# A spectral convolution fused with a patch-wise one on one core: w1 in small pieces, modes combined per image pair, masked columns left out, output rows behind every second unit

## The chip, the core and the metric

The kernel runs on one core of a Trainium2 chip, in float32. Its five engines have instruction streams of their own: TensorE (PE, with its weight loads as PEld), VectorE (DVE), ScalarE (ACT), GpSimd (POOL) and SyncE (SP, which only issues DMAs here). They meet at semaphores. Sixteen DMA engines move data between main memory and the on-chip SBUF; each DMA of this kernel is spread over all of them. PE adds into PSUM banks. The metric is the device time of one execution in microseconds (us), as the median of several runs; less is better.

## The reference

Two layers. The first takes x (16 images, 64 channels, 128 x 128), keeps its 20 x 20 lowest modes of a Hartley transform, mixes the 64 channels mode by mode with w1, transforms back, smooths the result along all four axes and multiplies it by a mask over the columns:

```python
x_ht = dht_2d(x)
out_ht = out_ht.at[:, :, :M1, :M2].set(compl_mul2d(x_ht[:, :, :M1, :M2], w1))
y = dht_2d(out_ht) / (H * W)
y = gaussian_smoothing_4d(y)
mask = (jnp.abs(jnp.fft.fftfreq(W)) <= 0.25).astype(y.dtype)
y = y * mask
```

compl_mul2d multiplies x's modes and the modes at the negated frequencies (_neg_k) with w1 and with its negated modes. The mask leaves columns 0 to 32 and 96 to 127. The second layer is a 1x1 convolution to 256 channels, a filter on the 8 x 8 Fourier coefficients of each patch, a 7 x 7 depthwise convolution, gelu, and a 1x1 convolution back to 64 channels:

```python
x = conv1x1(y, w_in) + b_in
xf = jnp.fft.rfft2(patches(x)) * fft_filter
x = unpatch(jnp.fft.irfft2(xf, s=(8, 8)))
x = gelu(depthwise7x7(x, w_dw) + b_dw)
return conv1x1(x, w_out) + b_out
```

## The kernel before

It runs six stages one after the other; each ends before the next begins, apart from some loads.

**operators** builds, for each of the 256 channels, the matrix that takes a patch's 64 coefficients through filter and depthwise convolution; one half of these tables (op1) is stored to main memory (op_scratch) while analyse already runs.

**analyse** takes x in 64 loads of 1 MB (n = 0 to 63), each 128 partitions, into seven buffers that lie in the tiles region and padded; load_x (L519) waits until PE has read the buffer's last content. For each n, PE transforms the rows (L433 into col_ps), DVE turns the result (turn_cols, L483), PE transforms the columns for two n together (L443), and DVE keeps the modes (keep_modes, L493). Eight n make an image pair: PE folds its modes (L453) and ACT copies them into raw, which is a part of the tile pair (L473). At the end DVE waits for all raw copies and combines each mode with the one at the negated frequency, for all 16 images at once: four additions (L507), one for each kind of index, because index 0 stays where it is, and one scaling (L511). SP's queue carries everything that is loaded: x, the stores of op1 between them, and at n = 32, once op1 is stored and its place in region is free, the two halves of w1 in two DMAs of 64 partitions x 12800 words (L411). mix starts when SP has seen w1 land and the engines are through.

**mix** is a hardware loop over the modes (PE L571), then DVE adds up (L605). **smooth** loads the 64 x 96 table sm_c (L626), clears its other half (POOL L630), and PE smooths over the channels (L640) into the tile padded.

**coefs** makes, for four quads of images and five groups g of columns (20 steps k), the patch coefficients. A step's groups of columns: live(k) lists the patch columns of 8 image columns in it, two of them in four of the groups. In group 2 there is one only, live(k) == [4], and the mask leaves one of its eight columns. The step has up to four blocks (pair of images, patch column s). PE fills, at a step's first block, the b banks of step k + 1 (L780, transform over rows) and the a banks of step k + 2 (L774, transform over columns), then does the block's c matmuls (L800). ACT copies the a banks to half_sum and the b banks to y (L820). DVE and ACT empty the c banks into the store buffers st[0] and st[1], one for each image pair of the quad (L862, L831); POOL writes bias terms (L873, L876). Each half has one buffer only, so what writes it in step k + 1 waits for the store of step k (SP, L755, 4 MB each).

**conv** runs 8 image pairs x 4 quarters q x 16 units u of four channels. SP loads the coefficients xs and the tables op for two units together, seven buffers deep (L956, L959). ACT and POOL make shifted copies (xsh, L1047 and L1049); PE applies the tables (L1014, L1016) into z_ps; ACT applies gelu into zs (L1070); DVE turns zs into zt in nine pieces for each half of a quarter (L1102), called "a" for the second half of the quarter before and "b" for the first half of this one. With zt turned, PE makes the eight output rows of the quarter before, out_row(i, q, j), behind units 4 to 11 (ROW_AT = 4), and DVE adds each to image (keep_row, L1121, L1119 in q = 1). The string ORDER[u] is DVE's order: a, b, or r for a row. out_row j needs the pieces a0 to a(j + 1); piece b(p) waits for row p, whose place in zt it takes. ACT waits at u = 0 for the last b of the quarter before and at u = 8 for the last a. POOL stores finished rows in the next pair's first units, one at every second unit from unit 8 on (L1188).

```python
ROW_AT = 4
ORDER = {0: "aa", 1: "aa", 2: "aa", 3: "a", 4: "ra", 5: "ra", 6: "r", 7: "r", 8: "rb", 9: "rb", 10: "rb", 11: "rb",
         12: "bb", 13: "bb", 14: "b", 15: ""}
```

## Time and profile before

| | |
|---|---|
| median of three runs | 2726.03 us (2725.37 to 2733.38) |
| the profiled execution itself | 2725.97 us |
| its span | 2724.2 us |
| busy in the span | PE 2546.3 (93%), DVE 1389.6 (51%), ACT 1531.1 (56%), POOL 669.5 (25%) |
| analyse | about 140 to 400 us |
| mix and smooth | to 478 us |
| coefs | to 1041 us |
| conv | 1049 to 2724 us |

The profile is one execution; times are microseconds from the start of its span. A row of the timeline gives the start of a run of like instructions, how long it lasts, the engine, the line, what is written from what, and in brackets how long the engine had been idle and what ended that. PE's share is an average: in analyse PE waits, in coefs and conv it hardly does. The chain that ended last in the span is mostly PE's work in conv.

### The profile page before, as it was taken

Reading aid. Unit: us, or ns where it says so; the run is one execution under the profiler, and the core shown is the slowest. Engines: PE = TensorE matmul, PEld = TensorE weight load, DVE = VectorE, ACT = ScalarE, POOL = GpSimd, SP = SyncE. Lnnn points to the kernel's source line nnn. Section 1 sums busy time; section 2 is a strip of 40 time slices with the busy share of each in tenths; the row PEclk is TensorE's granted clock in tenths of the full one; section 3 lists DMA queues with packets and bytes.
Section 4 is the critical chain, followed back from the end, with each engine's and each line's share of the span. In section 5 each row is a group of like instructions: output and inputs, shape, how many; then the busy total and the mean of one; then the engine's idle time right before and its main releaser. Section 6 shows DMA issues by size and latency. Waiting matters only on the chain.

```text
span 2724.2 us, 77554 instructions
## 1 busy us (share of the span) xinstructions
PE 2546.3 (93%) x33348; PEld 1965.1 (72%) x33348; DVE 1389.6 (51%) x1810; ACT 1531.1 (56%) x3176; POOL 669.5 (25%) x713
## 2 busy tenths in 40 slices
PE   8986778899999986999999999999999999999997
PEld 6422238677877876877877877877877877887784
DVE  7343465455564542555455555555545545545555
ACT  0400013455555545766766766766766766776673
POOL 0000001143544453223222222222222222222220
PEclk9998886899999998999999999999999999999998
DMA  3489950177778788657766767857856866866764
GB/s 101 185 305 305 325 171 1 75 324 335 326 318 337 305 371 273 198 176 234 259 189 228 266 184 228 269 182 228 269 185 225 270 189 223 269 193 221 248 198 177
DMA packets 494199, 637.49 MB, mean 234 GB/s; under 512 B 13207, under 2 KB 407170, under 8 KB 474882
## 3 DMA queue, kind: packets, MB, share of 16 engines
q1 hardware_dynamic: 485198, 570.45, 62.2%
q0 software_dynamic: 8672, 62.20, 5.8%
q8 instruction: 262, 4.29, 0.6%
q14 instruction: 67, 0.55, 0.1%
HBM read 380.68 MB, written 251.92 MB: 232 GB/s over the span
## 4 chain that ended last, share of the span: by engine, by line
PE 58%; DMA 3%; DVE 0%; issue 0%; POOL 0%; SPq 0%; ACT 0%; DVEq 0%; ACTq 0%; POOLq 0%
PE z_ps L1014 30%; PE z_ps L1016 15%; PE out_ps L993 13%; DMA op<-op_scratch 3%; POOL xsh L1049 0%; PE z_ps L993 0%; DVE zt L1102 0%; DVE image L1121 0%; SPq L956 0%; ACT zs L1070 0%; PE out_ps L1029 0%; DVEq L913 0%; ACT mid L1079 0%; ACTq L913 0%; DVE mid_out L1146 0%
## 5 line engine op out<-in xcount | busy, mean ns | idle before, releaser
L1014 PE MATMUL z_ps<-xsh,op 128*64 128x180 f32 x8192 | 1308.4, 317 | 32.7 <-POOL xsh L1049 32.1
L1014 PEld LDWEIGHTS z_ps<-xsh,op 128*64 128x64 f32 x8192 | 1095.5, 136 | 217.5 <-issue 170.2
L1016 PE MATMUL z_ps<-xs,op 128*64 128x160 f32 x8192 | 1238.6, 309 | 0.0
L1070 ACT ACTIVATE zs<-z_ps,bdw_all 128x198 f32<-128x198 f32 x2048 | 780.2, 439 | 448.2 <-PE z_ps L1016 407.8
L1016 PEld LDWEIGHTS z_ps<-xs,op 128*64 128x64 f32 x8192 | 909.8, 136 | 0.1
L1049 POOL COPY xsh<-xs 64x640 f32<-64x640 f32 x512 | 368.1, 721 | 1227.5 <-PE z_ps L1016 740.2
L1102 DVE STREAM_TRANSPOSE zt<-zs 128x704 f32<-128x704 f32 x576 | 480.9, 882 | 168.3 <-ACT zs L1070 141.7
L1121 DVE TENSOR_TENSOR image<-out_ps,image 128x704 f32<-128x704 f32 x376 | 292.3, 819 | 459.3 <-PE out_ps L993 459.3
L1047 ACT COPY xsh<-xs 64x640 f32<-64x640 f32 x512 | 371.4, 725 | 64.7 <-DMA op<-op_scratch 52.7
L993 PE MATMUL out_ps<-zt,wout_at 32*64 32x352 f32 x8064 | 364.0, 468 | 7.1 <-DVE image L1121 4.5
L862 DVE TENSOR_TENSOR coef_st<-c_ps,bias_f 128x512 f32<-128x512 f32 x360 | 232.5, 687 | 262.1 <-PE c_ps L800 234.8
L876 POOL TENSOR_TENSOR coef_st<-coef_st,bias_f 128x1536 f32<-128x1536 f32 x72 | 207.9, 2887 | 316.3 <-ACT coef_st L831 316.3
L800 PE MATMUL c_ps<-win_t,y 64*128 64x256 f32 x2304 | 258.2, 382 | 10.7 <-DVE coef_st L862 10.7
L800 PEld LDWEIGHTS c_ps<-win_t,y 64*128 64x128 f32 x2304 | 224.3, 189 | 44.6 <-DVE coef_st L862 12.3
L993 PEld LDWEIGHTS out_ps<-zt,wout_at 32*64 32x64 f32 x8064 | 149.8, 131 | 132.4 <-issue 41.1
L831 ACT COPY coef_st<-c_ps 128x512 f32<-128x512 f32 x216 | 133.2, 621 | 118.5 <-PE c_ps L800 100.3
L1119 DVE TENSOR_SCALAR image<-out_ps,bout 128x704 f32<-128x704 f32 (+1 forms) x128 | 107.2, 879 | 163.1 <-PE out_ps L993 163.1
L483 DVE STREAM_TRANSPOSE turned_cols<-col_ps 128x512 f32<-128x512 f32 x128 | 83.8, 693 | 177.7 <-PE col_ps L433 177.7
L774 PE MATMUL ab_ps<-now,cols_sb 100*32 100x256 f32 x2304 | 133.9, 386 | 13.6 <-DVE now L848 13.3
L473 ACT COPY pair<-raw_ps 64x400 f32<-64x400 f32 x16 | 7.9, 495 | 237.7 <-PE raw_ps L453 237.7
L780 PEld LDWEIGHTS ab_ps<-rows_sb,half_sum 128*128 128x128 f32 x1152 | 132.6, 191 | 6.4 <-issue 6.0
L780 PE MATMUL ab_ps<-rows_sb,half_sum 128*128 128x128 f32 x1152 | 136.2, 279 | 0.0
(94 smaller groups left out, 1232.1 us busy)
## 6 DMA issues: line engine op xcount, KB each, us to landing
coef_scratch<-coef_st SPq DMA_DIRECT2D x40, 4096.0 KB, 13.2
xs<-coef_scratch SPq DMA_DIRECT2D x256, 640.0 KB, 4.8
op<-op_scratch SPq DMA_DIRECT2D x256, 512.0 KB, 5.9
out<-image POOLq DMA_DIRECT2D x56, 1024.0 KB, 8.0
region<-in_x SPq DMA_DIRECT2D x36, 1024.0 KB, 12.1
padded<-in_x SPq DMA_DIRECT2D x28, 1024.0 KB, 11.9
op_scratch<-region SPq DMA_DIRECT2D x16, 512.0 KB, 11.4
out<-image SPq DMA_DIRECT2D x8, 1024.0 KB, 6.7
```

Of the source, the lines that this page charges most:

```text
L780: mm = nc.tensor.matmul(ab_ps[at % AB][:, i * H:(i + 1) * H], half_sum[step % 2][:, 4 * w4 + i, 128 * pair:128 * (pair + 1)], rows_sb[:], ...
L800: mm = nc.tensor.matmul(c_ps[r % CR][b][:, jj, :], y[k % 2][rows, pair, s, 2 * j:2 * j + 2].rearrange("i r x y -> i (r x y)"), win_t[rows, ...
L862: nc.vector.tensor_tensor(st[pair][:, b, :, s, 2 * jp:2 * jp + 2], c_ps[r % CR][b][:].rearrange("p j c -> p c j"), bias.broadcast_to([128, ...
L876: nc.gpsimd.tensor_tensor(part, part, bias.broadcast_to([128, C, 6]), ALU.add).then_inc(biased, 1)
L993: mm = nc.tensor.matmul(into[b * CI:(b + 1) * CI, bank, 0:4 * ROW].rearrange("o (y t x) -> o y t x", y=4, t=NT), wout_at[32 * r:32 * (r + ...
L1014: nc.tensor.matmul(tile[0:PF, :, ts, :], op[k][:, side, at, :], xsh[unit % SR][:, :, :, c].rearrange("p b g s j -> p b g (s j)"), start=si ...
L1016: mm = nc.tensor.matmul(tile[PF:128, :, ts, 0:NJ], op[k][:, side, at, :], xs[k][:, :, :, at], start=side == 0, stop=side == 1, skip_group_ ...
L1047: copy(moved[0:PF, :, :, 1:JR], nat[PF:128]).then_inc(up_done, 1)
L1049: copy(moved[PF:128, :, :, 0:NJ], nat[0:PF]).then_inc(down_done, 1)
L1070: nc.scalar.activation(zs[u // (UNITS // 2)][:, (u * CB + c) % 32 // 2, :, c % 2], z_ps[bank % 4][:, c % 2 * NCOL:(c % 2 + 1) * NCOL], ACT ...
L1102: nc.vector.transpose(zt[:, m, :, p, :], zs[m][:].rearrange("p c (t j) e -> p t j c e", j=JR)[:, :, p]).then_inc(turned, 1)
L1121: nc.vector.tensor_tensor(had[:, :, :, dst], rows[:, :, :, src], had[:, :, :, dst], ALU.add).then_inc(done, 1)
```

## The change

**w1.** SP issues it in 32 pieces of 64 partitions x 800 words, two (one for each half) behind each load of x from n = 32 to 47.

**Modes.** DVE's combine(p) handles one image pair, 5 instructions on runs of two images. For the pairs 0 to 6 it stands behind turn_cols of the seventh n of the next pair; only the last pair's stands at the end.

**Smoothing table.** sm_c is loaded by SP behind the last x, and its other half cleared by POOL, both inside analyse; smooth issues no load.

**Masked columns.** In group 2 (edge), the a fill is one bank with one column instead of four banks with eight, and the b fill two banks of one matmul instead of four of four. ACT copies the b result into column 0 of a tile of its own, y_edge, whose other columns POOL clears once at the start; the c matmuls read y_edge there.

**Rows.** The eight output rows stand behind units 1, 3, 5, 7, 9, 11, 12 and 14, and DVE's ORDER is written anew.

```diff
@@ analyse, SP
-                    for h in range(2):
-                        sp.dma_start(w1[h * CI:(h + 1) * CI], a["w1"][:, h * CI // 2:(h + 1) * CI // 2].rearrange("i o u v -> i o (u v)"))\
-                          .then_inc(w1_in, 16)
-            sp.wait_ge(w1_in, 32)
+                if STEPS // 2 <= n < STEPS // 2 + PIECES:
+                    for h in range(2):
+                        first, of = (n - STEPS // 2) * CI // 2 // PIECES, CI // 2 // PIECES
+                        sp.dma_start(w1[h * CI:(h + 1) * CI, first:first + of],
+                                     a["w1"][:, h * CI // 2 + first:h * CI // 2 + first + of].rearrange("i o u v -> i o (u v)")).then_inc(w1_in, 16)
             sp.wait_ge(op0_stored, 16)
+            sp.dma_start(sm_c[0:CI, :], a["sm_c"]).then_inc(smc_in, 16)
+            sp.wait_ge(w1_in, 32 * PIECES)
@@ analyse, POOL
+            nc.gpsimd.memset(sm_c[CI:128, :], 0.0).then_inc(smc_zero, 1)
@@ analyse, DVE
+            def combine(p):
+                dve.wait_ge(raw_kept, 2 * (p + 1))
+                two = slice(2 * p, 2 * p + 2)
+                zero, rest, back = slice(0, 1), slice(1, MODES), slice(MODES - 1, 0, -1)
+                for u, nu in ((zero, zero), (rest, back)):
+                    for v, nv in ((zero, zero), (rest, back)):
+                        nc.vector.tensor_tensor(pair[:, u, v, 0, two], raw[:, nu, nv, two], raw[:, u, v, two], ALU.add).then_inc(combined, 1)
+                dve.wait_ge(combined, 4 * (p + 1))
+                both = raw[:, :, :, two].rearrange("i u v b -> i (u v) b")
+                nc.vector.scalar_tensor_tensor(both, both, -2.0, pair[:, :, :, 0, two].rearrange("i u v b -> i (u v) b"), ALU.mult, ALU.add)
             for n in range(STEPS):
                 turn_cols(n)
                 if n % 2 and n >= 3:
                     keep_modes(n // 2 - 1)
+                if n % (2 * NL) == 6 and n > 2 * NL:
+                    combine(n // (2 * NL) - 1)
             keep_modes(GROUPS - 1)
-            dve.wait_ge(raw_kept, B)
...
+            combine(B // 2 - 1)
@@ coefs
+    def edge(k):
+        return live(k) == [4]
+    def first_banks(k):
+        return 1 if edge(k) else 4 * len(live(k))
+    def second_banks(k):
+        return 2 if edge(k) else 4 * len(live(k))
@@ coefs, PE
-                        for i in range(2):
+                        for i in range(1 if edge(step) else 2):
...
-                        pair, w4 = m // (2 * len(live(step))), m % (2 * len(live(step)))
-                        pe.wait_ge(ab_kept, place[first_bank(step, 2 * w4 + 1)] + 1)
-                        for i in range(4):
+                        of = second_banks(step) // 2
+                        pair, w4 = m // of, m % of
+                        pe.wait_ge(ab_kept, place[first_bank(step, 0 if edge(step) else 2 * w4 + 1)] + 1)
+                        for i in range(1 if edge(step) else 4):
...
+                    pixels = y_edge[:, pair] if edge(k) else y[k % 2][:, pair, s]
@@ coefs, ACT
+                    if kind == "a" and edge(step):
+                        dst, src = half_sum[step % 2][:, 0, :], src[:, 0:4 * CI]
...
+                    elif edge(step):
+                        if m == 0:
+                            act.wait_ge(edge_zero, 1)
+                            if step >= 2:
+                                act.wait_ge(c_done, ITEMS * before[step - 1])
+                        dst = y_edge[:, m, :, 0, :]
+                        src = src[:, 0:H].rearrange("p (r y) -> p r y", y=P)
@@ coefs, POOL
+            nc.gpsimd.memset(y_edge[:], 0.0).then_inc(edge_zero, 1)
@@ conv
-    ROW_AT = 4
...
+    ROWS_AT = (1, 3, 5, 7, 9, 11, 12, 14)
+    ORDER = {0: "aa", 1: "ra", 2: "a", 3: "ra", 4: "a", 5: "ra", 6: "a", 7: "ra", 8: "bb", 9: "rb", 10: "b", 11: "rb",
+             12: "rb", 13: "b", 14: "rb", 15: "b"}
@@ conv, PE
-                        if 0 <= u - ROW_AT < NJ and not (first and q == 0):
-                            out_row(i, q, u - ROW_AT)
+                        if u in ROWS_AT and not (first and q == 0):
+                            out_row(i, q, ROWS_AT.index(u))
```

SP in analyse, around the first of w1, before: L406 stores op1, L519 loads x and L411 is w1.

```order
L406 DMA op_scratch<-region 128x1024
L519 DMA padded<-in_x 128x8x256
L519 DMA region<-in_x 128x8x256 x4
L519 DMA padded<-in_x 128x8x256 x3
L519 DMA region<-in_x 128x8x256 x2
L411 DMA region<-in_w 64x12800 x2
L519 DMA region<-in_x 128x8x256 x2
L519 DMA padded<-in_x 128x8x256 x3
```

And now (L528 loads x, L414 is w1):

```order
L528 DMA padded<-in_x 128x8x256 x3
L528 DMA region<-in_x 128x8x256 x2
L414 DMA region<-in_w 64x800 x2
L528 DMA region<-in_x 128x8x256
L414 DMA region<-in_w 64x800 x2
L528 DMA region<-in_x 128x8x256
```

The two large loads of w1 have become sixteen pairs of small ones, one behind each x.

ACT in coefs, from the start of the first quad, before: L820 empties a banks to half_sum and b banks to y, L831 copies c banks to the store buffer.

```order
L820 COPY half_sum<-ab_ps 128x512 x16
L820 COPY y<-ab_ps 128x4x16x8 x16
L820 COPY half_sum<-ab_ps 128x512 x4
L831 COPY coef_st<-c_ps_1 128x256x2 x12
L820 COPY y<-ab_ps 128x4x16x8 x4
L820 COPY half_sum<-ab_ps 128x512 x8
```

And now (L841 for L820, L852 for L831):

```order
L841 COPY half_sum<-ab_ps 128x512 x16
L841 COPY y<-ab_ps 128x4x16x8 x16
L841 COPY half_sum<-ab_ps 128x256
L852 COPY coef_st<-c_ps_1 128x256x2 x12
L841 COPY y_edge<-ab_ps 128x16x8 x2
L841 COPY half_sum<-ab_ps 128x512 x8
```

The edge step's four a copies have become one of half the size, and its four b copies two small ones into y_edge; PE's fills for that step go from 32 to 4 and from 16 to 2 matmuls of the program, each of which the trace lists twice.

DVE in conv, over the end of one quarter and the start of the next, before: L1102 turns a piece, L1121 keeps a row (two instructions).

```order
L1121 TENSOR_TENSOR image<-out_ps,image 128x16x44
L1121 TENSOR_TENSOR image<-out_ps,image 128x16x36
L1102 STREAM_TRANSPOSE zt<-zs 128x22x32 x13
L1121 TENSOR_TENSOR image<-out_ps,image 128x16x44
L1121 TENSOR_TENSOR image<-out_ps,image 128x16x36
L1102 STREAM_TRANSPOSE zt<-zs 128x22x32
```

And now (L1124 and L1143):

```order
L1143 TENSOR_TENSOR image<-out_ps,image 128x16x44
L1143 TENSOR_TENSOR image<-out_ps,image 128x16x36
L1124 STREAM_TRANSPOSE zt<-zs 128x22x32 x4
L1143 TENSOR_TENSOR image<-out_ps,image 128x16x44
L1143 TENSOR_TENSOR image<-out_ps,image 128x16x36
L1124 STREAM_TRANSPOSE zt<-zs 128x22x32 x2
```

Thirteen pieces stood between the last row of one quarter and the first of the next; now it is four, and the rest stand between the rows.

## Rows read from the trace of the kernel before

**Rows 1.** Busy by stretch: from:to, us, five engines, PEclk, DMA share, GB/s.

```profile
525.00:1030.00 505.00, 489.59 (x5312) 396.52 (x5308) 271.17 (x384) 281.29 (x469) 237.27 (x88) 0.99 0.78 326
1049.00:2724.00 1675.00, 1643.95 (x24582) 1330.07 (x24578) 871.37 (x1090) 1151.83 (x2561) 402.58 (x584) 0.99 0.69 222
```

**Rows 2.** Same view, 10 us of analyse after w1 has landed.

```profile
290.00:300.00 10.00, 10.00 (x104) 4.76 (x100) 5.27 (x9) 0.98 (x2) 0.00 (x0) 1.00 1.09 348
```

**Rows 3.** Timeline of SP around op1 and w1: start, us, operation.

```profile
202.74 0.44 SPq L519 DMA_DIRECT2D padded<-in_x  x1
...
206.76 0.44 SPq L519 DMA_DIRECT2D padded<-in_x  x1
...
239.82 3.58 SPq L411 DMA_DIRECT2D region<-in_w  x2
```

**Rows 4.** Landing times of the two w1 loads, line L411.

```profile
DMA to landing us min/median/max: 26.5/33.0/39.5
```

**Rows 5.** Timeline of PE in analyse, idle time and releaser in brackets.

```profile
285.12 5.53 PE L433 MATMUL col_ps<-region,basis_h_sb 64*64 64x512 f32 x32 [29.15 <-DMA region<-in_x]
```

**Rows 6.** Timeline of all engines from analyse into mix.

```profile
385.49 7.02 DVE L507 TENSOR_TENSOR pair<-pair 64x16 f32<-64x16 f32 x4 [3.13 <-ACT pair L473]
392.54 6.82 DVE L511 SCALAR_TENSOR_TENSOR pair<-pair 64x6400 f32<-64x6400 f32 x1
```

**Rows 7.** Groups by line, analyse: busy, mean ns, then idle before and releaser.

```profile
L483 DVE STREAM_TRANSPOSE turned_cols<-col_ps 128x512 f32<-128x512 f32 x128 | 83.8, 693 | 177.7 <-PE col_ps L433 177.7
```

**Rows 8.** Busy by stretch, before mix and in mix; third from the end: PEclk.

```profile
387.90:399.60 11.70, 0.00 (x0) 0.00 (x0) 11.42 (x2) 0.00 (x0) 0.00 (x0) 0.50 0.00 0
399.60:444.20 44.60, 42.88 (x800) 42.77 (x800) 31.76 (x58) 26.04 (x20) 15.18 (x20) 0.50 0.00 1
```

**Rows 9.** Timeline of all engines from mix into smooth.

```profile
445.25 7.02 DVE L605 TENSOR_TENSOR pair<-pair 64x16 f32<-64x16 f32 x4
...
454.65 5.52 PE L640 MATMUL chan_ps<-sm_c_sb,pair 128*100 128x96 f32 x31 [10.46 <-DMA sm_c_sb<-in_sm_c]
```

**Rows 10.** Timeline of PE in coefs, fills of one edge step.

```profile
650.79 3.71 PE L774 MATMUL ab_ps<-now,cols_sb 100*32 100x256 f32 x64
...
668.44 3.88 PE L780 MATMUL ab_ps<-rows_sb,half_sum 128*128 128x128 f32 x32
```

**Rows 11.** Timeline of SP in coefs, first store of a step's pair.

```profile
664.46 50.75 SPq L755 DMA_DIRECT2D coef_scratch<-coef_st  x5
```

**Rows 12.** Line L755, the store issued second in that pair.

```profile
L755 SPq DMA_DIRECT2D coef_scratch<-coef_st x1: 359/359/359, 671.3 to 671.3; - x1
...
DMA to landing us min/median/max: 16.1/16.1/16.1
```

**Rows 13.** Timeline of DVE where the next step first writes st[1].

```profile
687.41 1.28 DVE L862 TENSOR_TENSOR coef_st<-c_ps,bias_f 128x512 f32<-128x512 f32 x2
```

**Rows 14.** Chain that ended last, in conv: start, us, what.

```profile
1126.05 1.37 PE out_ps L993 x32
...
1130.01 1.37 PE out_ps L993 x32
...
1153.48 1.37 PE out_ps L993 x32
...
1286.34 1.37 PE out_ps L993 x32
...
1293.19 9.48 DMA op<-op_scratch
...
1311.30 1.37 PE out_ps L993 x32
```

**Rows 15.** Waits of PE in conv: waiting and awaited, us, times, longest.

```profile
PE z_ps L1014 <- POOL xsh L1049: 9.3, 9, 3.7
```

**Rows 16.** Busy by stretch, some units of conv without rows.

```profile
1709.20:1714.30 5.10, 5.10 (x70) 4.82 (x68) 4.17 (x6) 4.59 (x12) 1.94 (x3) 1.00 1.01 360
```

**Rows 17.** Timeline of DVE at the start of a quarter.

```profile
1142.12 5.67 DVE L1102 STREAM_TRANSPOSE zt<-zs 128x704 f32<-128x704 f32 x7 [4.18 <-ACT zs L1070]
```

More of the change, by code:

```diff
@@ L183, in build @@
                 operators(nc, a, op_d, dc_d, region, xin, x_in, op0_stored, win_t, wout_t, wout_at, bias_f, bdw, bdw_all, bout)
-                with nc.sbuf_tensor("pair", [128, MODES, MODES, 2, B], F32) as pair:
+                smc_in, smc_zero = (ctx.enter_context(nc.semaphore(n)) for n in ("smc_in", "smc_zero"))
+                with nc.sbuf_tensor("pair", [128, MODES, MODES, 2, B], F32) as pair, nc.sbuf_tensor("sm_c_sb", [128, NFAST], F32) as sm_c:
                     w1 = region[:, 0:CI // 2 * NM].rearrange("i (o m) -> i o m", m=NM)
-                    analyse(nc, a, pair, w1, xin, region, op_d, x_in, op0_stored, ctx)
+                    analyse(nc, a, pair, sm_c, w1, xin, region, op_d, x_in, op0_stored, smc_in, smc_zero, ctx)
                     mix(nc, pair[0:CI], w1)
-                    smooth(nc, a, pair, padded)
+                    smooth(nc, pair, sm_c, smc_in, smc_zero, padded)
             coefs(nc, a, gauss, padded, win_t, bias_f, coef_d)
@@ L347, in _, with analyse @@
                                         lam[:], ALU.mult).then_inc(op_kept, 1)
-def analyse(nc, a, pair, w1, xin, region, op_d, x_in, op0_stored, ctx):
+def analyse(nc, a, pair, sm_c, w1, xin, region, op_d, x_in, op0_stored, smc_in, smc_zero, ctx):
     CS = 16
@@ L500, in _ @@
                     keep_modes(n // 2 - 1)
+                if n % (2 * NL) == 6 and n > 2 * NL:
+                    combine(n // (2 * NL) - 1)
             keep_modes(GROUPS - 1)
-            dve.wait_ge(raw_kept, B)
-            zero, rest, back = slice(0, 1), slice(1, MODES), slice(MODES - 1, 0, -1)
-            for u, nu in ((zero, zero), (rest, back)):
-                for v, nv in ((zero, zero), (rest, back)):
-                    last = nc.vector.tensor_tensor(pair[:, u, v, 0, :], raw[:, nu, nv, :], raw[:, u, v, :], ALU.add)
-            last.then_inc(combined, 1)
-            dve.wait_ge(combined, 1)
-            nc.vector.scalar_tensor_tensor(raw.rearrange("i u v b -> i (u v) b"), raw.rearrange("i u v b -> i (u v) b"), -2.0,
-                                           pair[:, :, :, 0, :].rearrange("i u v b -> i (u v) b"), ALU.mult, ALU.add)
+            combine(B // 2 - 1)
 def load_x(sp, a, xin, x_in, n):
@@ L605, in _, with smooth @@
                     nc.vector.tensor_tensor(pair[:, u, v, 0, :], pair[:, u, v, 0, :], pair[:, nu, nv, 1, :], ALU.add)
-def smooth(nc, a, pair, padded):
+def smooth(nc, pair, sm_c, smc_in, smc_zero, padded):
     with ExitStack() as ctx:
@@ L622, in smooth @@
         block = ctx.enter_context(nc.Block())
-        @block.sync
-        def _(sp):
-            sp.dma_start(sm_c[0:CI, :], a["sm_c"]).then_inc(smc_in, 16)
-        @block.gpsimd
-        def _(pool):
-            nc.gpsimd.memset(sm_c[CI:128, :], 0.0).then_inc(smc_zero, 1)
         @block.tensor
```

25 lines of the change are left out of this document (11 added, 14 removed).

## The prediction

> **What bounds the kernel now.** The busy time by stretch comes first. In coefs PE works 489.6 of 505.0 us and in conv 1644.0 of 1675.0, both at the full granted clock [rows 1]: there, time is won by taking PE work away (only part 4 does) or by closing PE's few waits (part 5). Analyse is the other way round: PE waits for x and the DMA engines are always taken, 348 GB/s at a share of 1.09 in a stretch where x alone is loaded [rows 2]. Between analyse and coefs nothing overlaps, so DVE's tail ahead of mix and the table that smooth waits for count in full. The timelines of the five places that the diff touches give the prices, and the chain and the waits of conv what is late there. The five parts lie in five stretches one after the other; their gains add.
>
> **1. w1 in 32 pieces: DMA only.** Both loads were issued at 239.82, the second about 3 us after the first, within the 3.58 of the row [rows 3]. They landed 26.5 and 39.5 us after issue [rows 4], at 266.3 and 282.3. So the second 3.28 MB (64 partitions x 12800 words) took 16.0 us, 205 GB/s, where x's rate of 348 makes it 9.4. PE stood idle 29.15 us until the next piece of x [rows 5]. The same bytes still pass; what can change is w1's rate. Each piece still fills 64 partitions, and the pieces for the two halves stand next to each other and to x in the queue. If the 16 engines run in step, each piece goes at 205 GB/s and nothing is gained; if they are so far out of step that one half's piece always runs beside other work, both reach x's rate and 2 x (16.0 - 9.4) = 13.2 is gained. No row is nearer to one end, so I take the middle, **6.6**, and keep 0 and 13.2.
>
> The Trainium skill ("SBUF — State Buffer", section "Door 1") says that 64 partitions reach only half of the 16 ports; the 205 beside 348 agrees, and by this rule the sum would be without part 1's gain.
>
> More and smaller transfers need not cost by themselves: with a 0.5 MB store of op1 between them, loads of x were issued 4.02 us apart [rows 3], against 1.05 MB / 348 = 3.01 alone, so such a store cost 1.0 us, which is its bytes.
>
> **2. Modes combined per pair.** The tail is 7.02 us for four additions over 6400 elements in all and 6.82 for the scaling over 6400 [rows 6], 385.49 to 399.36, or 1.066 ns an element. After, only the last pair's 800 elements are left: 0.85 + about 0.6 for four instructions, 0.95 for the scaling, 0.1 between them, 2.5 in all. Gain 13.87 - 2.5 = **11.3**. The operands are now runs of two elements; were each element twice as dear, 8.9 would be left, so the bounds are 8.9 and 11.5; I take the single price, since it is the price of DVE's rows. The seven other combines sit behind turn_cols on DVE, and the next turn_cols queues behind them; it has room, because DVE waited 177.7 us for PE there, over 64 steps 2.8 each [rows 7], and turn_cols' result is wanted only for every second x. Mix does not gain a faster clock: it was half (1.2 GHz) already at 387.9 and all through mix [rows 8], and mix would now begin after 388.
>
> **3. Smoothing table.** DVE's last addition of mix ends at 445.25 + 7.02 = 452.27, and PE starts smooth at 454.65, waiting for sm_c [rows 9]. With the table long there, all but about 0.3 of 2.38 goes: **2.1**. The extra DMA and the memset on POOL hide behind the last x loads.
>
> **4. Masked columns.** Once in each of four quads, the edge group's a fill is 64 matmuls in 3.71 us and its b fill 32 in 3.88 [rows 10]. After: 8 x 58 ns = 0.46 and 4 x 121 = 0.49, each with 0.25 for the banks' hand-over; PE loses 3.0 and 3.1 in two steps that follow each other, 6.1 x 4 = 24.4. But the stores stand close behind. A step's pair of stores begins at 664.46 [rows 11]; the second, issued at 671.3, lands 16.1 later [rows 12], at 687.4. DVE first writes that half of the buffer in the next step with the second of the two instructions of [rows 13], at 688.0: a slack of 0.6. The first shortened step comes 3.0 earlier, so DVE, ACT and soon PE stall 2.4 there and it keeps 0.6. In the second, the first half's store was issued 3.0 earlier too, which DVE's later stall doesn't touch, so the pair lands about 3.0 earlier and the 3.0 to 3.1 is kept. So 3.6 a quad, **14.4**. Bounds: 8 (2.0 a quad, if the second step keeps little more than half) and 24 (stores that start earlier also end faster).
>
> **5. Rows behind every second unit.** A unit with a row takes 3.95 (1126.05 to 1130.01); from the eighth row to the next quarter's first are 23.47, that is 3.95 and eight units of 2.44; a row costs 1.51 wherever it stands [rows 14]. So a quarter stays at 8 x 3.95 + 8 x 2.44 = 51.1, and PE's work is the same. What can go are waits for loads. From 1286.34 to 1311.30 the same stretch took 24.96, 1.49 more, and the chain has 9.48 us of the load of op in it [rows 14]. POOL's copy, which passes these waits on, held PE nine times, 9.3 us in all [rows 15]. They fall in the units without rows, where two units and thus a load take 4.88 while POOL's stores run: the DMA engines were at 1.01 and 360 GB/s there [rows 16]. With a row in one of two units a load comes every 6.39; load (1.18 MB) and store (1.05 MB) make 349 GB/s, which just fits. I take **9**, bounds 0 and 12 (a little more than 9.3, since smaller stalls outside the row exist as well).
>
> **The sum**: 6.6 + 11.3 + 2.1 + 14.4 + 9 = 43.4, against the profiled execution's 2725.97, which is the median (2726.03) within 0.1: **2682.6**.
>
> **The rivals.** *B, everything lands*: w1 at x's rate and stores that don't bind; 13.2 + 11.3 + 2.1 + 24.4 + 9 = 60.0, so 2666. For it: the engines need be out of step by only one piece, 1.0 us at 205 GB/s; against: the 0.6 of slack. *C, w1 gains nothing*: 36.8, so 2689. For it: the pieces still fill 64 partitions, which 205 GB/s belongs to. *E, the second-order gains fail*: loads still collide (part 5 gives 0), coefs keeps 8, w1 gains 0; 11.3 + 2.1 + 8 = 21.4, so 2705; with one of the three 2695. For it: 349 GB/s is all that x's stretch moved. *D, slower*: out_row 0 now stands behind unit 1 on PE and needs the transposes of pieces 0 and 1, which need the last gelu of the quarter before. A quarter begins four units of 2.44 after the last row, at 1130.01 + 1.51 + 9.76 = 1141.3; DVE's first transpose begins at 1142.12 and seven take 5.67 [rows 17], so two end at 1143.7. PE comes to row 0 after two units, at 1146.2: a margin of 2.4. Beyond it every us costs 31 (all quarters with rows), and part 5's gain is gone; from 34.4 / 31 = 1.1 us beyond, 3.5 late in all, the whole change is slower; with 2 us beyond, 2726 + 62 - 34 = 2754. Also possible there: ACT waits at unit 8 for the ninth transpose, by my count about 1 us, which the four banks of z absorb. Against it: the margin, and the same transposes and gelus have less to do at once.
>
> A price per transfer would end on that side too: the Trainium skill ("DMA: Bandwidth & Descriptors", section "Anatomy of one DMA") gives about 2.0 us fixed for one DMA; by that as an estimate 30 more in the queue would add 60 us, 2743. The op1 stores of [rows 3] show none of it, so I give it no more than 1 in 100, within D.
>
> **How the numbers follow.** Forecast 0.53, B 0.15, C 0.15, E 0.10, D 0.04; 0.03 for a change that comes out within 0.3% (8 us, about what a measurement tells from no change), by several of E's failures and a small wait. Faster by over 0.3%: 0.93; within: 0.03; slower: 0.04. The range reaches to B's time and below it by the unknown ends (2660) and up to E's (2705).
>
> **What the profile after would show.** (1) No idle of PE near 29 us in analyse; the last x lands 6.6 earlier; if PE's work of analyse ends when it did, C. (2) Only about 2.5 us of DVE between the last raw copy and mix. (3) Smooth starting 0.3 behind DVE's last addition. (4) a and b fills of 8 and 4 matmuls, and in the next step DVE, or ACT and PE, waiting for a store, about 2.4 once a quad; no such wait means B's end, one in each of both steps the lower bound. (5) Quarters of 51.1 to 51.2 us with no wait for POOL's copy; a wait of out_row for the transposes in unit 1 means D. Wrong altogether would be the forecast if the stretches did not add: if an earlier end of coefs met the first loads of conv later.

## The result, and the profile after

The changed kernel takes 2703.61 us as the median of four runs (2700.36 to 2709.86), the kernel before, in the runs beside it, 2729.65: a ratio of 0.9902, 95% interval 0.9883 to 0.992. That is faster by about 1%, inside the range that was given, but by some 21 to 26 us where 43 were forecast. The profiled execution went from a span of 2724.2 to one of 2703.4, by 20.8 us. The page after:

```profile
span 2703.4 us, 76919 instructions
...
PE 2535.5 (94%) x33012; PEld 1949.3 (72%) x33012; DVE 1398.6 (52%) x1845; ACT 1505.3 (56%) x3156; POOL 671.6 (25%) x714
```

The stages still follow one another, so the two traces can be laid side by side, mark by mark. Every mark is the start (or the end) of a row shown here or ahead of the prediction, or of the row that answers to it in another trace.

| stretch, from mark to mark | before | after | change | forecast |
|---|---|---|---|---|
| span's start to SP's first issue of w1 | 239.82 | 238.02 | -1.8 | 0 |
| to SP's issue of the last x | 124.8 | 139.8 | +15.0 | -6.6 |
| to DVE's first addition of the (last) combine | 20.9 | 23.3 | +2.4 | 0 |
| to the first copy of mix | 14.3 | 2.6 | -11.7 | -11.3 |
| mix, to DVE's last additions | 45.5 | 45.5 | 0.0 | 0 |
| to PE's first matmul of smooth | 9.4 | 7.5 | -1.9 | -2.1 |
| smooth, to the first a fill of coefs | 35.5 | 37.1 | +1.6 | 0 |
| coefs, to the end of PE's last c matmul | 535.4 | 523.3 | -12.1 | -14.4 |
| to the first matmul of conv | 22.8 | 24.1 | +1.3 | 0 |
| conv, to the end of the span | 1675.8 | 1662.2 | -13.6 | -9.0 |
| sum | 2724.2 | 2703.4 | -20.8 | -43.4 |

The first line lies ahead of w1; of the change it holds only two of the new combines and POOL's short clearing for the table. The kernels below have it between 238.4 and 239.5, with these and without (e7), so it is not the change's doing. The forecasts for combine and table hold closely, coefs gave a little less than forecast and conv more, and w1 is upside down. Of the three small costs that were not foreseen, the +1.6 is shown below to be the change's; the +2.4 comes and goes with TensorE's clock, and for the line of the +1.3 the kernels below have 21.9 to 25.1. The rows of each follow, in the order of the stages.

**w1.** SP's timeline after (start, us, operation), with the last of the sixteen pairs and the last x; it answers to [rows 3]:

```profile
238.02 3.54 SPq L414 DMA_DIRECT2D region<-in_w  x2
241.60 0.59 SPq L528 DMA_DIRECT2D region<-in_x  x1
242.62 2.29 SPq L414 DMA_DIRECT2D region<-in_w  x2
...
324.97 0.59 SPq L528 DMA_DIRECT2D region<-in_x  x1
325.59 5.50 SPq L414 DMA_DIRECT2D region<-in_w  x2
331.14 0.59 SPq L528 DMA_DIRECT2D region<-in_x  x1
...
377.79 3.36 SPq L528 DMA_DIRECT2D padded<-in_x  x1
```

Sixteen steps of one x and two pieces take from 238.02 to 331.14, 5.82 us each (4.75 for each of the first three, 6.07 for the others). One x alone is 3.01 and two pieces at the 205 GB/s that w1 had in one go are 2.0: serial work would be 5.0. So the pieces are not hidden beside x, they are dearer there than alone. PE's long idle of 29.15 us [rows 5] is gone, but spread, not saved (PE's timeline after, idle time in brackets; one such gap at nearly every x):

```profile
261.64 3.69 PE L438 MATMUL col_ps<-region,basis_h_sb 64*64 64x512 f32 x16 [4.30 <-DMA region<-in_x]
...
280.18 3.58 PE L438 MATMUL col_ps<-padded,basis_h_sb 64*64 64x512 f32 x16 [3.01 <-DMA padded<-in_x]
```

And the rate over the stretch (busy by stretch: five engines, PEclk, DMA share, GB/s) is 242 GB/s with the engines always taken, where x alone had 348 at the same share [rows 2]:

```profile
245.00:330.00 85.00, 51.65 (x364) 17.74 (x360) 26.03 (x42) 1.97 (x4) 0.00 (x0) 0.85 1.10 242
```

The trace also records each packet of a DMA with its size and time, and these show which of the two pays. In this stretch a 1 KB packet of x takes 0.076 us on average, against 0.051 where x is alone (before, 300 to 360). A 3.2 KB packet of w1 takes 0.215, and in e2 below, with no x between, 0.218. So x is slowed beside w1, and w1 is not slowed beside x.

**The tail of analyse** (timeline after of PE and DVE; it answers to [rows 6]):

```profile
396.09 4.46 PE L458 MATMUL raw_ps<-fold_sb,modes 128*64 128x40 f32 x40 [0.80 <-DVE modes L498]
...
401.11 1.19 DVE L508 TENSOR_TENSOR pair<-pair 64x2 f32<-64x2 f32 x4 [5.07 <-ACT pair L478]
402.34 0.98 DVE L511 SCALAR_TENSOR_TENSOR pair<-pair 64x800 f32<-64x800 f32 x1
403.75 1.85 DVE L591 COPY w_at<-region 64x640 f32<-64x640 f32 x2 [0.43 <-PEq L570]
```

The combine that is left takes 1.19 + 0.98 in place of 7.02 + 6.82. Ahead of it, the last fold of PE takes 4.46 us, and took 2.52 before:

```profile
382.40 2.52 PE L453 MATMUL raw_ps<-fold_sb,modes 128*64 128x40 f32 x40 [0.79 <-DVE modes L493]
```

After, the granted clock goes to half (1.2 GHz) as the fold begins: it is 1.00 from 395 to 396 and 0.52 from 396 to 400.6; before, it is 1.00 through the fold. That is most of the +2.4 of the third line.

**Smooth and the start of coefs** (timelines after; the first answers to [rows 9]):

```profile
449.22 7.02 DVE L614 TENSOR_TENSOR pair<-pair 64x16 f32<-64x16 f32 x4
...
456.73 1.65 PE L639 MATMUL chan_ps<-sm_c_sb,pair 128*100 128x96 f32 x8 [8.57 <-PEq L536]
```

```profile
481.23 1.81 POOL L889 MEMSET y_edge<- 128x2048 f32 x1 [36.45 <-POOLq L619]
481.27 2.31 DVE L866 TENSOR_SCALAR now<-padded 100x1024 f32<-100x1024 f32 x1 [0.53 <-PEq L619]
```

PE follows DVE's last addition (456.24) by 0.49 us in place of 2.38. But in the second fence POOL clears y_edge in just the 2 us in which DVE begins coefs' first table, and DVE's instruction takes 2.31. PE's first a fill waits for that chain: +1.6. DVE's timeline before has the same instruction at 0.69 in that place, but also this:

```profile
479.23 0.69 DVE L845 TENSOR_SCALAR now<-padded 100x1024 f32<-100x1024 f32 x1 [0.53 <-PEq L610]
...
644.62 2.07 DVE L845 TENSOR_SCALAR now<-padded 100x1024 f32<-100x1024 f32 x1
```

At 644.62 POOL was in an addition of its own (L876, 643.25 to 646.14). Both times DVE's instruction ends 0.54 to 0.55 us behind POOL's (646.69 behind 646.14, 483.58 behind 483.04). So the price of POOL's work at such a moment stood in the trace before.

**Coefs** (timelines after of PE and of DVE in the second quad; they answer to [rows 10] and [rows 13]):

```profile
652.47 0.64 PE L784 MATMUL ab_ps<-now,cols_sb 100*32 100x256 f32 x8
...
669.13 0.71 PE L791 MATMUL ab_ps<-rows_sb,half_sum 128*128 128x128 f32 x4
```

```profile
663.86 5.21 DVE L883 TENSOR_TENSOR coef_st<-c_ps,bias_f 128x512 f32<-128x512 f32 x8 [2.30 <-DMA coef_scratch<-coef_st]
...
685.87 5.26 DVE L883 TENSOR_TENSOR coef_st<-c_ps,bias_f 128x512 f32<-128x512 f32 x8 [0.19 <-DMA coef_scratch<-coef_st]
```

The fills are 0.64 and 0.71 us instead of 3.71 and 3.88, and in the first shortened step DVE waits 2.30 us for the store, in the second 0.19.

**Conv** (the chain and PE's waits after; they answer to [rows 14] and [rows 15]):

```profile
1138.16 1.37 PE out_ps L1015 x32
1144.55 1.37 PE out_ps L1015 x32
...
1150.94 1.37 PE out_ps L1015 x32
```

```profile
PE out_ps L1051 <- ACT mid L1101: 1.4, 1, 1.4
PE z_ps L1036 <- DVE mid_out L1168: 0.6, 1, 0.6
```

A row comes every 6.39 us, as two units with one row should; a quarter, from 1087.01 to 1138.16, takes 51.15. The two waits are all that PE has from 1060 to 2670: none for POOL's copy is left after the start.

### The profile page after: what moved, and what is told of

It reads as the page before. It is cut to its first block, busy times and chain, and to the rows that moved or that the text cites. A ratio compares the mean times of both kernels' runs of the same rounds, so it can differ in the third digit from the quotient of the medians.

```text
span 2703.4 us, 76919 instructions
## 1 busy us (share of the span) xinstructions
PE 2535.5 (94%) x33012; PEld 1949.3 (72%) x33012; DVE 1398.6 (52%) x1845; ACT 1505.3 (56%) x3156; POOL 671.6 (25%) x714
## 4 chain that ended last, share of the span: by engine, by line
PE 60%; DVE 0%; DMA 0%; issue 0%; ACT 0%; DVEq 0%; POOL 0%; SPq 0%; ACTq 0%; POOLq 0%
PE z_ps L1036 33%; PE z_ps L1038 15%; PE out_ps L1015 13%; DMA op<-op_scratch 0%; DVE zt L1124 0%; DVE image L1143 0%; ACT zs L1092 0%; POOL xsh L1071 0%; PE out_ps L1051 0%; DVEq L935 0%; ACT mid L1101 0%; SPq L978 0%; ACTq L935 0%; DVE mid_out L1168 0%; DVEq L1123 0%
## 5 line engine op out<-in xcount | busy, mean ns | idle before, releaser
L1036 PE MATMUL z_ps<-xsh,op 128*64 128x180 f32 x8192 | 1304.5, 317 | 24.7 <-POOL xsh L1071 24.1
L1092 ACT ACTIVATE zs<-z_ps,bdw_all 128x198 f32<-128x198 f32 x2048 | 771.4, 439 | 467.2 <-PE z_ps L1038 373.3
L1143 DVE TENSOR_TENSOR image<-out_ps,image 128x704 f32<-128x704 f32 x376 | 292.5, 820 | 553.8 <-PE out_ps L1015 553.8
L1124 DVE STREAM_TRANSPOSE zt<-zs 128x704 f32<-128x704 f32 x576 | 487.7, 886 | 42.0 <-issue 26.0
L812 PE MATMUL c_ps<-win_t,y 64*128 64x256 f32 x2048 | 232.5, 384 | 18.1 <-DVE coef_st L883 18.1
L812 PEld LDWEIGHTS c_ps<-win_t,y 64*128 64x128 f32 x2048 | 201.7, 190 | 48.7 <-DVE coef_st L883 21.5
L852 ACT COPY coef_st<-c_ps 128x512 f32<-128x512 f32 x216 | 132.0, 622 | 130.8 <-PE c_ps L812 97.0
L784 PE MATMUL ab_ps<-now,cols_sb 100*32 100x256 f32 x2080 | 122.3, 388 | 16.8 <-DVE now L869 14.9
L791 PEld LDWEIGHTS ab_ps<-rows_sb,half_sum 128*128 128x128 f32 x1040 | 119.9, 191 | 6.4 <-issue 6.0
L791 PE MATMUL ab_ps<-rows_sb,half_sum 128*128 128x128 f32 x1040 | 123.5, 279 | 0.0
## 6 DMA issues: line engine op xcount, KB each, us to landing
coef_scratch<-coef_st SPq DMA_DIRECT2D x40, 4096.0 KB, 13.2
region<-in_x SPq DMA_DIRECT2D x36, 1024.0 KB, 12.1
op_scratch<-region SPq DMA_DIRECT2D x16, 512.0 KB, 11.3
```

The costliest lines, as they stand in the source:

```text
L791: mm = nc.tensor.matmul(ab_ps[at % AB][:, i * H:(i + 1) * H], half_sum[step % 2][:, 4 * w4 + i, 128 * pair:128 * (pair + 1)], rows_sb[:], ...
L812: mm = nc.tensor.matmul(c_ps[r % CR][b][:, jj, :], pixels[rows, 2 * j:2 * j + 2].rearrange("i r x y -> i (r x y)"), win_t[rows, :], start= ...
L1036: nc.tensor.matmul(tile[0:PF, :, ts, :], op[k][:, side, at, :], xsh[unit % SR][:, :, :, c].rearrange("p b g s j -> p b g (s j)"), start=si ...
L1092: nc.scalar.activation(zs[u // (UNITS // 2)][:, (u * CB + c) % 32 // 2, :, c % 2], z_ps[bank % 4][:, c % 2 * NCOL:(c % 2 + 1) * NCOL], ACT ...
L1124: nc.vector.transpose(zt[:, m, :, p, :], zs[m][:].rearrange("p c (t j) e -> p t j c e", j=JR)[:, :, p]).then_inc(turned, 1)
L1143: nc.vector.tensor_tensor(had[:, :, :, dst], rows[:, :, :, src], had[:, :, :, dst], ALU.add).then_inc(done, 1)
```

## The experiments

All of them are told with the stretch from SP's first issue of w1 to its issue of the last x, where w1 is the matter. A stage is compared with the same stage of another trace. e6, e8, e9 and e10 were run once each; what is read from them are stretches of their traces.

### Two large loads again

```diff
-                if STEPS // 2 <= n < STEPS // 2 + PIECES:
+                if n == STEPS // 2:
                     for h in range(2):
-                        first, of = ...
+                        sp.dma_start(w1[h * CI:(h + 1) * CI], a["w1"][:, h * CI // 2:(h + 1) * CI // 2]...)
```

> The changed kernel, but w1 again in two large loads of 64 partitions at n = 32. Read: the stretch from the first w1 issue to the issue of the last x, 124.8 us before (239.82 to 364.60) and 139.8 after the change (238.02 to 377.79). If the small pieces alone lengthened it, it is 124.8 again and the span 15 shorter than after's 2703.4, near 2688. If something else of the change (the combines on DVE, the table) slowed analyse, it stays near 139.8.

```profile
239.07 3.52 SPq L413 DMA_DIRECT2D region<-in_w  x2
...
364.55 2.87 SPq L527 DMA_DIRECT2D padded<-in_x  x1
```

The stretch is 125.5 us, the span 2688.2, 15.2 below the changed kernel's. The median is 2691.89, a ratio of 0.9854 (0.9838 to 0.987). So 14.3 of the 15.0 are the pieces', and the combines and the table of smooth cost no more than the other 0.7 in this stretch.

### All pieces in a row

```diff
-                if STEPS // 2 <= n < STEPS // 2 + PIECES:
+                if n == STEPS // 2:
+                    for piece in range(PIECES):
                         for h in range(2):
```

> The changed kernel, but all 32 pieces of w1 issued in a row at n = 32, with no x between them. Theory 'beside x': a 64-partition load slows the x that runs beside it, so without x between, w1 costs its 32 us whole and the stretch from first w1 issue to last x issue is 124.8 as before. Theory 'per transfer': each small load costs about 0.47 us more than its bytes (5.95 us a step less 3.01 for x and 2 x 1.0), wherever it stands: the stretch stays at 139.8.

```profile
239.16 23.57 SPq L415 DMA_DIRECT2D region<-in_w  x32
...
359.93 3.34 SPq L529 DMA_DIRECT2D padded<-in_x  x1
```

120.8 us: with no x between them the 32 pieces are 4 to 5 us cheaper than the two large loads. So "per transfer" falls; a small piece is not dear as such, it is dear beside x. Nor does anything like the fixed 2 us show that the Trainium skill ("DMA: Bandwidth & Descriptors", section "Anatomy of one DMA") gives for one DMA issued by GpSimd: 30 more of SP's in the queue made the stretch shorter. The span is 2687.1, only 1.1 below e1's, as the clock went to half at the last fold in this trace (4.49 us for 2.52); the ratio is 0.9841 (0.9824 to 0.9858).

### Half as many changes between x and w1

```diff
-                if STEPS // 2 <= n < STEPS // 2 + PIECES:
+                if STEPS // 2 <= n < STEPS // 2 + PIECES and n % 2 == 0:
                     for h in range(2):
-                        first, of = (n - STEPS // 2) * CI // 2 // PIECES, CI // 2 // PIECES
+                        first, of = (n - STEPS // 2) * CI // 2 // PIECES, CI // PIECES
```

> The changed kernel, but w1 in 16 pieces of 64 partitions x 1600 words, one for each half behind every second x from n = 32 to 46: the same bytes beside the same x, half as many changes between x and w1. The changed kernel's stretch is 139.8, e2's, without any x between, 120.8. If each change from x to w1 and back costs (19 / 16 = 1.2 us), it is 120.8 + 9.5 = 130. If what costs is w1's bytes beside x, it stays at 139.8.

```profile
239.44 3.53 SPq L414 DMA_DIRECT2D region<-in_w  x2
...
376.65 3.34 SPq L528 DMA_DIRECT2D padded<-in_x  x1
```

137.2 us: 2.6 less than 139.8, where half the changes would have given 130. It goes with the bytes of w1 that move beside x, hardly with how often the queue changes over.

### 128 partitions, first try

```diff
-                    for h in range(2):
-                        sp.dma_start(w1[h * CI:(h + 1) * CI, first:first + of], ...)
+                    sp.dma_start(w1[:, first:first + of],
+                                 a["w1"].rearrange("i (h o) u v -> h i o (u v)", h=2)[:, :, first:first + of])
```

> The changed kernel, but each pair of w1 pieces is one load of 128 partitions x 800 words behind each x. Theory 'ports' (64 partitions hold w1 to 205 GB/s, and slow x beside it): a step is 1.46 MB at 348 GB/s = 4.19 us instead of 5.95, so the stretch is 139.8 - 16 x 1.76 = 111.6 and the span near 2675. Theory 'per transfer': 16 transfers with 0.47 each on top, 119. If the number of partitions does not matter, 132 to 140.

> The changed kernel, but w1 as one load of 128 partitions x 12800 words at n = 32. Theory 'ports': 6.55 MB at 348 GB/s = 18.8 us instead of 32: the stretch is 111.6, the span near 2675, and as long as with 16 loads of 128 partitions. If the 205 GB/s came from something else than the 64 partitions (the length of 51200 bytes per partition, say), it is 124.8 and the span 2688.

The diff is that of e3; e4 has the same source in one load. Both miss, and for a reason of their own: the stretches are 230.4 and 213.9 us, the spans 2792.0 and 2778.4 (ratios 1.0234 and 1.0168). Twenty microseconds inside the single large load:

```profile
260.00:280.00 20.00, 0.00 (x0) 0.00 (x0) 0.00 (x0) 0.00 (x0) 0.00 (x0) 0.50 0.12 54
```

A DMA share of 0.12 is 2 of 16 engines, at 27 GB/s each. The packets of e4 agree: two of w1 are on their way at a time, for 121 of the 126 us that it takes. The source's outermost dimension is 2 (the halves h); e9 below, without it, ran on all engines. So a DMA is not spread over all sixteen as a matter of course, and these two runs say nothing on partitions.

### 128 partitions over all engines

```diff
+                    sp.dma_start(w1[:, :], a["w1"].rearrange("i (h o) u v -> (i h) o (u v)", h=2))
```

> As e1, but w1 as one load of 128 partitions x 12800 words whose source is one run of 128 rows, so that it can be spread over all 16 engines (e4's source began with a dimension of 2 and moved on 2 engines); row 2i + h comes from input channel i, so that the output is another one: this run is for the time of the load alone. Theory 'partitions' (64 of them hold w1 to 205 GB/s): 18.8 us instead of 32, the stretch from first w1 issue to last x issue falls from e1's 125.5 to about 112. Theory 'source' (w1's rows in main memory are slow to read, whatever they are written to): it stays at 125.

> As e9, in 16 loads of 128 partitions x 800 words, one behind each x (again another output). The changed kernel's stretch is 139.8, with 64 partitions a load. If what costs 19 us there is that half of the partitions are written while x is on its way, whole ones cost nothing: 112, as e9. If it is the change between x's 1 KB packets and w1's 3.2 KB packets itself, it stays 15 to 19 above e9.

```profile
238.65 2.88 SPq L412 DMA_DIRECT2D region<-in_w  x1
...
345.28 2.90 SPq L525 DMA_DIRECT2D padded<-in_x  x1
```

The diff is that of e9; e10 cuts the same load into sixteen. Both put w1's rows into another order than the work needs, so they are for the times alone. The stretch is 106.6 us with one load and 107.4 with sixteen (238.70 to 346.10), both shorter than the 112 expected; the spans are 2670.2 and 2670.3. The rates while w1 moves, two large loads of 64 partitions (e1), one of 128 (e9), and sixteen of 128 beside x (e10):

```profile
245.00:270.00 25.00, 7.04 (x44) 1.81 (x40) 5.71 (x11) 0.00 (x0) 0.00 (x0) 0.69 1.12 227
```

```profile
242.00:256.00 14.00, 7.92 (x64) 2.30 (x56) 8.24 (x15) 0.00 (x0) 0.00 (x0) 0.92 1.06 424
```

```profile
245.00:300.00 55.00, 42.18 (x366) 15.77 (x368) 26.61 (x46) 1.99 (x4) 0.00 (x0) 0.97 1.07 362
```

The same bytes from the same tensor over the same 16 engines, in rows of the same 51200 bytes (e1 and e9), move at 424 GB/s instead of 227 (x on either side included); a packet of 51200 bytes takes 1.91 us in place of 3.98. Beside x nothing is lost: 362, with x's packets at 0.050 us. So it is the 64 partitions at a time that hold w1 down, and it is these that slow x when both are on their way. One other difference was not varied alone: in e9 and e10 the rows that are read follow each other in main memory, where the other kernels step over the other half's. e12, with the old step and both halves at once, moves w1 at 325 GB/s where one queue moves it at 261 (e11), so the step is not the whole of it.

### Both halves from two queues

```diff
@@ SP at n = 32: the 16 pieces of partitions 0 to 63
@@ ACT, after the copies of the third pair
+                    act.wait_ge(rows_summed, STEPS // 2 - NX_IN + 1)
+                    act.wait_ge(op1_stored, 16 * PIECES)
+                    for piece in range(PIECES):
+                        act.dma_start(w1[CI:2 * CI, ...], ...)
```

> As e2 (all w1 pieces in a row at n = 32), but the 16 pieces of the lower 64 partitions go out from SP and the 16 of the upper 64 from ACT at the same time, after ACT's copies of the third pair. Theory 'ports' (64 partitions at a time hold w1 to 205 GB/s, both halves at a time do not): 6.55 MB at 348 GB/s = 18.8 us instead of the 28 that e2 needed, so the stretch from first w1 issue to last x issue falls from e2's 120.8 to about 111.6 and the span by 9. If the engines take both halves in step, or the limit is not the half, it stays at 120 or grows.

The stretch is 125.1 us (238.92 to 363.98), the span 2688.0, the ratio 0.9838 (0.9821 to 0.9854): 4.3 longer than e2's, as the rival theory had it. But ACT's half began at 237.4, while x was still queued at SP, so for much of its time it ran beside x. The run could not tell the two apart; e12 below is the cleaner one.

### The rows alone

```diff
-    ROW_AT = 4
+    ROWS_AT = (1, 3, 5, 7, 9, 11, 12, 14)
+    ORDER = {0: "aa", 1: "ra", ...
```

> The kernel before with the new rows and ORDER alone. By the traces conv went from 1675.8 us (1048.4 to 2724.2) to 1662.2 (1041.2 to 2703.4). If that is the rows' doing, this kernel's conv takes 1662.2 too, no wait for POOL's copy is left between 1060 and the end, and the span is 13.6 below before's. If conv only gained because coefs ended earlier or otherwise, it stays near 1675.8.

```profile
1051.54 0.53 PE L1014 MATMUL z_ps<-xsh,op 128*64 128x180 f32 x1 [22.14 <-POOL xsh L1049]
```

Conv begins at 1051.54 and ends at 2715.3, 1663.8 us: 12.0 less than before, with no wait for POOL's copy after the start. The gain is the rows' own. The median is 2715.3, the ratio 0.993 (0.9913 to 0.9946). The span fell by 8.9 only: in this trace the last fold of analyse was slow (4.49 us for 2.52), and coefs, the same program as before, took 537.8 us for 535.4.

### Half the bytes stored in coefs

```diff
-                    sp.dma_start(coef_d[first:first + 2, g]..., st[pair][:]...)
+                    sp.dma_start(coef_d[first:first + 1, g]..., st[pair][:, 0:1]...)
```

> As e2, but coefs stores only one image of each pair (half the bytes), and conv reads that image twice; it leaves out the other images' coefficients. Read: from the first a fill to the last c matmul, 535.4 us before (490.15 to 1025.57) and 523.3 after (493.81 to 1017.08). If the stores keep the masked columns from paying, the rest of PE's 24.4 and the waits for stores of the last steps go: near 502. If something else keeps it, 520 or more.

PE's first a fill and last c matmuls, and what is left of waits for stores (line waited for, us, times, longest):

```profile
475.18 16.67 PE L785 MATMUL ab_ps<-now,cols_sb 100*32 100x256 f32 x256 [14.93 <-DVE now L870]
...
961.44 11.49 PE L813 MATMUL c_ps<-win_t,y 64*128 64x256 f32 x104 [1.54 <-DVE coef_st L884]
```

```profile
ACT coef_st L853 <- DMA coef_scratch<-coef_st: 3.6, 1, 3.6
...
DVE coef_st L884 <- DMA coef_scratch<-coef_st: 2.0, 1, 2.0
```

From 475.18 to 972.93 are 497.8 us, 25.5 below the changed kernel's 523.3 and below the 502 expected. With half the bytes a quad, from its first c matmul to the next one's, is 6.5, 5.9 and 6.3 us shorter than before: all of the 6.1 that the masked columns take off PE comes through. PE's waits at the end of coefs, which follow DVE's for the stores, shrink from 10.7 us before to 1.5. The stores hold the gain back.

### w1 behind the last x, and y_edge cleared later

```diff
@@ analyse, SP, behind the loop over n
+            for piece in range(PIECES):
+                for h in range(2):
+                    sp.dma_start(w1[h * CI:(h + 1) * CI, first:first + of], ...)
@@ coefs, POOL
-            nc.gpsimd.memset(y_edge[:], 0.0).then_inc(edge_zero, 1)
...
+                    if k == 0 and n == 0:
+                        nc.gpsimd.memset(y_edge[:], 0.0).then_inc(edge_zero, 1)
```

> The changed kernel, but all w1 pieces are issued behind the last x, and the clearing of y_edge on POOL stands behind the first block of coefs instead of beside DVE's first table. In e2 the DMA engines have nothing to do from the last x's landing (about 372) to the start of mix (385.7), while PE, ACT and DVE finish the last pair. With w1 there, x lands 28 us earlier and the finish lies beside w1: mix should start when w1 has landed, 372 to 374, 12 to 13 us earlier than in e2. The clearing: the time from smooth's first matmul to the first a fill, 35.5 before and 37.1 after, is 35.5 again. Together the span is 13 to 15 below e2's 2687.1, near 2673. If w1 alone goes slower at the end, or mix does not start with its landing, the first gain is smaller.

DVE at the end of analyse and the rate there; then PE in smooth and at its first a fill:

```profile
358.30 0.98 DVE L511 SCALAR_TENSOR_TENSOR pair<-pair 64x800 f32<-64x800 f32 x1
368.73 1.85 DVE L591 COPY w_at<-region 64x640 f32<-64x640 f32 x2 [9.44 <-PEq L570]
```

```profile
350.00:360.00 10.00, 5.72 (x46) 4.53 (x42) 2.87 (x6) 0.98 (x2) 0.00 (x0) 0.50 1.04 261
```

```profile
421.68 22.13 PE L639 MATMUL chan_ps<-sm_c_sb,pair 128*100 128x96 f32 x128 [8.54 <-PEq L536]
457.12 13.26 PE L784 MATMUL ab_ps<-now,cols_sb 100*32 100x256 f32 x197 [13.31 <-DVE now L869]
```

mix begins at 368.73 instead of e2's 385.74, 17 us earlier, 4 more than expected: the last x was issued 30.3 us earlier, not 28, and w1's 6.55 MB at 261 GB/s are 25 us, not 28. DVE is through with the last pair at 359.3 and waits 9.44 us for the rest of w1. From smooth's first matmul to the first a fill are 35.4 us: the 1.6 is gone, so the clearing beside DVE's table was its cause (DVE's instruction takes 0.69 here, and 2.31 in e1 and e2, where POOL clears as in the changed kernel). The span is 2669.6, the median 2671.69, the ratio 0.9772 (0.9756 to 0.9789).

### The same, with the halves from two queues

```diff
@@ SP: the 16 pieces of partitions 0 to 63 behind the last x
@@ ACT, after the copies of the seventh pair
+                    act.wait_ge(rows_summed, STEPS - 3)
+                    for piece in range(PIECES):
+                        act.dma_start(w1[CI:2 * CI, ...], ...)
```

> As e11, but the lower half's pieces of w1 are issued by SP behind the last x and the upper half's by ACT at about the same time (after its copies of the seventh pair and the rows of n = 60), so that both halves of the partitions are written at once with hardly any x beside them; in e5 the upper half ran beside x for much of its time. If two queues let both halves go at the rate of the 128-partition load (16 to 19 us for w1 instead of about 25), w1 lands near 360 and mix starts at about 361, when DVE has combined the last pair, instead of 368.7: the span is near 2662. If the engines take both queues in step, or take turns, mix starts within 1 us of 368.7 again and the span is 2669 to 2671.

```profile
359.02 0.98 DVE L515 SCALAR_TENSOR_TENSOR pair<-pair 64x800 f32<-64x800 f32 x1
365.81 1.85 DVE L595 COPY w_at<-region 64x640 f32<-64x640 f32 x2 [5.80 <-PEq L574]
```

```profile
350.00:360.00 10.00, 5.53 (x48) 4.57 (x48) 4.35 (x9) 0.97 (x2) 0.00 (x0) 0.67 1.04 325
```

w1 moves at 325 GB/s in the ten microseconds in which e11 had 261, and mix begins 2.9 us earlier. That lies between the two expectations: two queues, with little x beside them, give part of what whole partitions gave. The span is 2664.0, the median 2667.28, the ratio 0.9766 (0.9738 to 0.9795). It is the fastest version that does the whole work, 2.3% below before; against e11 the intervals overlap.

## Why the prediction was right and where it was wrong

**Step 1, w1: the step that failed.** It was priced between 0 and a gain of 13.2; it cost 15.0, by e1 14.3 of it through the pieces. The rate of 205 GB/s and the idle of 29.15 us were read rightly, and rival C named the reason, that the pieces still fill 64 partitions. What was wrong was the lower bound. "If the engines run in step, nothing is gained" took serial work as the worst that could happen, and no row showed a 64-partition load and x on their way together; the op1 stores of [rows 3], which showed no cost, take from 128 partitions and go the other way. A loss was never excluded by a reason. e2 and e6 show that the loss belongs to w1's bytes beside x, and e9 and e10 that it belongs to 64 partitions. The section of the Trainium skill that the prediction named ("SBUF — State Buffer", "Door 1") has 64 partitions reach only half of the ports; 227 against 424 GB/s agrees with it. It doesn't say that x beside such a load is slowed more than serial work would be, and the prediction had no rival for it. The packets show that x pays (0.076 us for 0.051) and w1 does not; why x's packets slow is open.

**Step 2, combine: right**, 11.7 for 11.3; two-element runs cost DVE next to nothing extra (0.98 us for 800 elements, 0.95 forecast). The seven hidden combines did hide: e1's stretch to the last combine is 21.1, against 20.9 before. What no term had is the slow fold ahead of it, 4.46 us in place of 2.52, with the copies behind it drawing apart. It is not shown to be the change's doing. e7, whose analyse is the program of before, had it too (4.49), and e10, with w1 in pieces behind each x, did not (2.52). Of the fourteen traces eight have the slow fold. What decides it was not tested.

**Step 3, table: right**, 1.9 for 2.1.

**Step 4, masked columns: the mechanism right, to the step.** A wait of 2.4 for the store in the first shortened step and none in the second was forecast; 2.30 and 0.19 came in the second quad, and 2.2 to 2.4 for the first in the others. Coefs gave 12.1 for 14.4: 2.5 ahead of the first c matmul, 2.5, 3.7 and 2.6 from one quad's first c matmul to the next one's, and 0.8 behind the last, where PE waited for the stores to the end, as before. The missing 2.3 is no more than two traces of the old coefs differ by (535.4 and 537.8 in e7); with the masked columns left out and whole stores all traces have 523.0 to 524.9. e8 shows that the stores are the limit. Not foreseen was y_edge's clearing. The prediction has no term for it, but DVE's instruction beside it took 2.31 instead of 0.69 us, and e11 takes the 1.6 away by moving it.

**Step 5, rows: right in kind, small in size**, 13.6 (12.0 alone, in e7) for 9, above the bound of 12. The nine waits of 9.3 are gone. In all, PE's idle time in conv fell by 10.3 (31.3 to 21.0) and its busy time by 3.3 (1644.6 to 1641.2), and the latter was not followed up. Rival D did not happen: PE waits nowhere for a transpose in unit 1.

**The sum.** 21.6 of the 22.6 us that are missing are w1's. Without step 1 the forecast was 36.8, and e1, which leaves w1 as it was, gave 36.0 by its span (2724.2 to 2688.2). The other errors, +2.4, +1.6, +1.3, +2.3 and +0.2 against -4.6, -1.8 and -0.4, about cancel. So the time fell into the range by luck, through its breadth and not by its middle: the range's upper end, made of rival E's failures, covered a loss that nobody had named. (E with one of its three gains kept sums to 2696 to 2698, not 2695; nothing hangs on it.)

## What to carry to other kernels

Where a stage is bound by DMA, splitting a transfer and spreading it between others hid nothing here; what helped was a better rate (e9, e10) or an idle stretch of the DMA engines. That stretch was at the stage's end: w1 behind the last x gained 17 us over the best place inside for loads of 64 partitions (e2). Loads of 128 inside had mix begin almost as early (370.2 in e10, 368.7 in e11); both together were not tried. Look at how many partitions a transfer writes before asking how large it is, and price the mixture of two kinds of transfer from a row that shows both, or leave the bound open below nothing. A memset on an idle POOL is not free when DVE works on SBUF at that moment, and a row of the trace before, with DVE beside POOL, would have given the price.

## What the runs showed of the hardware

- The same 6.55 MB over 16 engines moved at about 227 GB/s into 64 partitions at a time (e1, x on either side included), at 424 into 128 (e9). In small pieces of 64 partitions, w1 alone moved at 261 from one queue (e11) and at 325 with the halves from two (e12).
- A load of 64 partitions slows a load of 128 that runs beside it: 242 GB/s for the mixture, against 362 when w1 was written in 128 (e10). A 1 KB packet of the 128-partition load took 0.076 us there, 0.050 in e10 and 0.051 alone.
- A DMA whose source begins with a dimension of 2 ran on 2 of 16 engines, 54 GB/s (e4).
- POOL's clearing of 128 x 2048 words and DVE's instruction over 100 x 1024 elements, at the same time, took 1.81 and 2.31 us; the DVE one alone takes 0.69. Beside an addition of POOL's it took 2.07 (before), and both times it ended 0.54 to 0.55 us behind POOL's instruction.
- The granted clock fell to half at or ahead of PE's last fold in eight of the fourteen traces (after, e2 and e7 among them) and not in the others (before, e1, e10), 2 us of difference in the tail. Before and e7 have the same program up to conv.
